# An attention layer with a routed FFN: sorted tokens in 32 dense tiles and seven single-expert units, in place of 39 padded tiles

## The diff under test

The sorted tokens are laid out without padding, in 32 tiles. A tile's dense part (4 blocks) uses the experts e and e+1 of its first token's group e, and the two halves are no longer accumulated together: the results stand side by side in PSUM, and VectorE adds each to `y_sb` under a mask per row (first expert where the row's group is e, second where it is at most e+1). What rows of later groups still need comes from seven "extra" units, one for each border between groups, which run ahead of the 32 tiles: unit f takes the tile in which group f+1 begins and computes expert f+2 alone (W1 block, Relu, W2 block), reading the weights straight from the table. Their masked sums, with bias and what the unit before it left in the same tile, are stored to DRAM as `init_rows`, beside the eight pair biases. Each of the 32 tiles first gathers its initial `y_sb` rows from there with one more indirect DMA. So there are 32 x 4 + 7 x 2 = 142 blocks of matmuls, and still 39 row gathers and transposes. The steps' times change too: units from step 7 every 2.6 steps, tiles from step 26.2 every 6.9. Some index arithmetic moves from before the first score to steps 5.7 to 14.05. A store of one zero row and the padding rows of both DRAM tensors go away.

```diff
-FT = NT + (EXP * (P - 1)) // P
+NX = EXP - 1
+FT = NX + NT
...
-EXPERTS_AT = (-40.5, -39.9)
-FIRST_TILES = 3
 TOKENS_AT = -45
 ROWS_AT = (-44, -43.9, -43.8)
+EDGES_AT = -43.7
 INVERT_AT = -40
-Y_ROW_AT = -39
+EXTRAS_AT = 5.7
+GROUPS_AT = (9.05, 11.05, 13.05, 14.05)
+STACKS_BEHIND = 1
 W1_LAST_AT = -47.9
 SMALL_AT = 1.33
 ONES_AT = 3
 FFN_FIRST = 7.0
-FFN_PACE = 6.2
-H1, D0, D1 = 1.01, 3.3, 3.85
-TT = 1.5
+EXTRA_PACE = 2.6
+STATIC_FIRST = 26.2
+FFN_PACE = 6.9
+TX, DX = 2.4, 3.2
+PAIR_AT = (16, 17, 18)
+INIT_AHEAD = 1
+H1, D0, D1 = 1.5, 3.3, 4.5
...
     t = FFN_FIRST
-    for f in range(FT):
-        at(LOADS_AT[f] if f < len(LOADS_AT) else t - 6, "load_tile", f)
+    for f in range(NX):
+        at(LOADS_AT[f] if f < len(LOADS_AT) else t - 6, "load_x", f)
+        at(t - TX, "turn_tile", f)
+        at(t, "hidden", f, 0)
+        at(t + DX, "down", f)
+        at(t + DX + 0.05, "store_z", f)
+        t += EXTRA_PACE
+    t = STATIC_FIRST
+    for f in range(NX, FT):
+        at(t - 6, "load_x", f)
+        at(PAIR_AT[f - NX] if f - NX < WB else t - 6, "load_pair", f)
+        at(t - INIT_AHEAD, "load_y_init", f)
...
-                elif kind == "load_tile":
+                elif kind == "store_b2":
+                    sp.wait_ge(table_ready, 1)
+                    sp.dma_start(init_rows[0:EXP, :].rearrange("(a e) d -> a e d", a=1),
+                                 tab[0:1, 0:EXP, T_B2:T_B2 + D]).then_inc(b2_stored, 16)
+                elif kind == "store_z":
                     f = s[1]
-                    if f == 0:
+                    sp.wait_ge(z_ready, f + 1)
+                    sp.dma_start(init_rows[EXP + P * f:EXP + P * (f + 1), :], z[:, f % 2, :]).then_inc(z_stored[f % 2], 16)
+                elif kind == "load_pair":
+                    tile = s[1] - NX
+                    if tile == 0:
                         sp.wait_ge(texp_ready, 1)
                         sp.wait_ge(expert_loaded, 16 * 3)
                         sp.wait_ge(table_ready, 1)
-                    if f == FIRST_TILES:
-                        sp.wait_ge(texp_ready, 2)
-                    if f >= WB:
-                        sp.wait_ge(y_ready, f - WB + 1)
-                    e = sp.value_load(texp[0:1, f:f + 1], min_val=0, max_val=EXP - 1)
-                    sp.dma_start(pair[:, f % WB, :], table[:, bass.ds(e * TW, PW)]).then_inc(pair_loaded[f % WB], 16)
+                    if tile >= WB:
+                        sp.wait_ge(y_ready, tile - WB + 1)
+                    e = sp.value_load(texp[0:1, tile:tile + 1], min_val=0, max_val=EXP - 1)
+                    sp.dma_start(pair[:, tile % WB, :], table[:, bass.ds(e * TW, PW)]).then_inc(pair_loaded[tile % WB], 16)
...
+                elif kind == "load_y_init":
+                    tile = s[1] - NX
+                    if tile == 0:
+                        pool.wait_ge(init_row_ready, 1)
+                        pool.wait_ge(b2_stored, 16)
+                        for i in range(2):
+                            pool.wait_ge(z_stored[i], 16 * len(range(i, NX, 2)))
+                    if tile >= YB:
+                        pool.wait_ge(y_stored[tile % YB], 16 * (tile // YB))
+                    pool.indirect_dma_start(
+                        y_sb[:, tile % YB, :], None, init_rows,
+                        bass.IndirectOffsetOnAxis(ap=init_row[:, tile:tile + 1], axis=0)).then_inc(y_init[tile % YB], 16)
                 elif kind == "store_tile":
                     f = s[1]
-                    if f == 0:
-                        pool.wait_ge(y_row_ready, 1)
-                    pool.wait_ge(gate_ready, f + 1)
+                    tile = f - NX
+                    pool.wait_ge(gate_ready, tile + 1)
                     pool.indirect_dma_start(
-                        y_rows, bass.IndirectOffsetOnAxis(ap=y_row[:, f:f + 1], axis=0),
-                        y_sb[:, f % YB, :], None).then_inc(y_stored[f % YB], 16)
+                        y_rows, bass.IndirectOffsetOnAxis(ap=inverse[:, f:f + 1], axis=0),
+                        y_sb[:, tile % YB, :], None).then_inc(y_stored[tile % YB], 16)
...
-                link(v.tensor_scalar(tile_base[:, :], shared[:, EXP:2 * EXP], P - 1.0, None, ALU.add))
-                link(v.tensor_copy(full_i, tile_base[:, :]))
-                link(v.tensor_scalar(full_i, full_i, 7, None, ALU.logical_shift_right))
-                link(v.tensor_copy(tiles_of[:, :], full_i))
-                link(v.tensor_tensor_scan(tile_end[:, :], tiles_of[:, :], zeros[:, 0:EXP], 0.0, ALU.add, ALU.add))
-                link(v.tensor_tensor(tile_base[:, :], tile_end[:, :], tiles_of[:, :], ALU.subtract))
-                v.scalar_tensor_tensor(base[:, :], tile_base[:, :], float(P), shared[:, 0:EXP],
-                                       ALU.mult, ALU.add).then_inc(counts_read, 1)
+                link(v.tensor_tensor_scan(group_end[:, :], shared[:, EXP:2 * EXP], zeros[:, 0:EXP], 0.0, ALU.add, ALU.add))
+                link(v.tensor_tensor(group_first, group_end[:, :], shared[:, EXP:2 * EXP], ALU.subtract))
+                v.tensor_tensor(base[:, :], group_first, shared[:, 0:EXP], ALU.add).then_inc(counts_read, 1)
...
+            def find_extras():
+
+                firsts = group_first[:, 1:EXP]
+                dve.wait_ge(place_ready, 1)
+                link(v.tensor_scalar(place_x, edge_tile[:, :], float(P), place[:, 1, 0:1], ALU.mult, ALU.add))
+                link(v.tensor_tensor(reached_x, place_x.unsqueeze(2).to_broadcast([P, NX, NX]),
+                                     firsts.unsqueeze(1).to_broadcast([P, NX, NX]), ALU.is_ge))
+                link(v.tensor_reduce(group_x, reached_x, AX.X, ALU.add))
+                v.tensor_tensor(same_tile[:, 1:NX], edge_tile[:, 1:NX], edge_tile[:, 0:NX - 1], ALU.is_equal)
+                link(v.tensor_tensor(group_x, group_x, iota[:, 1:EXP], ALU.subtract))
+                link(v.scalar_tensor_tensor(of_edge[:, :], group_x, 0.0, inside[:, :], ALU.is_equal, ALU.mult))
+                link(v.scalar_tensor_tensor(uses_extra[:, :], group_x, 1.0, inside[:, :], ALU.is_equal, ALU.mult))
+                link(v.tensor_tensor(uses_extra[:, :], uses_extra[:, :], of_edge[:, :], ALU.add))
+
+            def find_groups(part):
+
+                firsts = group_first[:, 1:EXP]
+                if part == 0:
+                    link(v.tensor_tensor(reached, place[:, :, :].unsqueeze(3).to_broadcast([P, 3, NT, NX]),
+                                         firsts.unsqueeze(1).unsqueeze(1).to_broadcast([P, 3, NT, NX]), ALU.is_ge))
+                elif part == 1:
+                    link(v.tensor_reduce(group, reached, AX.X, ALU.add))
+                    v.tensor_copy(texp[:, :], group[:, 0, :]).then_inc(texp_ready, 1)
+                elif part == 2:
+                    link(v.tensor_tensor(above, group[:, 1, :], group[:, 0, :], ALU.subtract))
+                    v.tensor_scalar(first_expert[:, :], above, 0.0, None, ALU.is_equal)
+                    v.tensor_scalar(second_expert[:, :], above, 1.0, None, ALU.is_le)
+                    link(v.tensor_scalar(z_row, group[:, 2, :], float(P), place[:, 1, 0:1], ALU.mult, ALU.add))
+                elif part == 3:
+                    link(v.scalar_tensor_tensor(z_row, z_row, float(EXP - P), group[:, 1, :], ALU.add, ALU.subtract))
+                    link(v.scalar_tensor_tensor(z_row, above, 0.0, z_row, ALU.is_gt, ALU.mult))
+                    v.tensor_tensor(init_row[:, :], z_row, group[:, 1, :], ALU.add).then_inc(init_row_ready, 1)
...
+                elif kind == "down" and s[1] < NX:
                     f = s[1]
+                    o = (f + 1) * TW + T_B2
+                    if f == 0:
+                        dve.wait_ge(table_ready, 1)
+                    if f >= 2:
+                        dve.wait_ge(z_stored[f % 2], 16 * (f // 2))
+                    link(v.tensor_scalar(z[:, f % 2, :], table[:, o:o + D], of_edge[:, f:f + 1], None, ALU.mult))
+                    if f >= 1:
+                        dve.wait_ge(z_ready, f)
+                        link(v.scalar_tensor_tensor(z[:, f % 2, :], z[:, (f - 1) % 2, :], same_tile[:, f:f + 1],
+                                                    z[:, f % 2, :], ALU.mult, ALU.add))
                     dve.wait_ge(shared_filled, fills[s])
-                    if f >= 2:
-                        dve.wait_ge(shared_filled, fills[("down", f - 2)])
-                    for c in range(FC):
-                        last = v.tensor_scalar(hT[:, f % 2, FC + c, :], shared[:, c * P:(c + 1) * P],
-                                               pair[:, f % WB, TW + T_B1 + c:TW + T_B1 + c + 1], 0.0,
-                                               ALU.add, ALU.max)
-                    last.then_inc(hid_ready[1], 1)
+                    v.scalar_tensor_tensor(z[:, f % 2, :], shared[:, 0:D], uses_extra[:, f:f + 1], z[:, f % 2, :],
+                                           ALU.mult, ALU.add).then_inc(z_ready, 1)
```

(105 more changed lines are left out.)

99 lines of the change are left out of this document (52 added, 47 removed).

## The computation

```python
def _L0_ffn_ref(x, W1, b1, W2, b2):          # x: the normalised input, 4096 tokens of 128
    x_flat = x.reshape(-1, d)
    h = jnp.mod(x_flat[:, :TOP_K].sum(axis=1).astype(jnp.int32), E)
    sel = jnp.stack([h, jnp.mod(h + 1, E)], axis=1)     # experts h and h+1 of 8
    def step(acc, params):
        e, W1e, b1e, W2e, b2e = params                  # 128x512 and 512x128 each
        w = jnp.any(sel == e, axis=1).astype(x.dtype) / TOP_K
        y = jnp.maximum(x_flat @ W1e + b1e, 0.0) @ W2e + b2e
        return (acc + w[:, None] * y, None)
...
x = L0_attn_hidden_states                    # 8 x 512 x 128
xn = _layernorm(x, axis=-1)
s = _L0_attn_ref(xn, ...)                    # 8 heads of 16, softmax, layer norm, Wo
g = _silu(_L0_ffn_ref(xn, ...))
return x + s * g
```

## Where the time went without the edit

| | before |
|---|---|
| median of 3 runs | 439.44 us (438.9 to 439.56) |
| the profiled execution, its own time | 439.29 us |
| span of its trace | 437.3 us |
| mean granted clock | 0.982 |
| TensorE matmul busy | 399.8 us (91%) |
| VectorE busy | 287.2 us (66%) |
| ScalarE busy | 268.1 us (61%) |
| GpSimd busy | 129.6 us (30%) |
| chain of waits: TensorE | 72% of the span |

### One profiled run, no edit

One profiled execution on the slowest core, in us unless ns is written; L12 is line 12 of the kernel. 1 busy time (PEld: TensorE's weight loads), 2 busy tenths in 40 slices (PEclk: granted clock), 3 DMA queues, 4 the chain that ended last, 5 costly groups with the idle time before them and its releaser, 6 DMA issues.

```text
span 437.3 us, 8669 instructions
## 1 busy us (share of the span) xinstructions
PE 399.8 (91%) x2687; PEld 260.1 (59%) x2688; DVE 287.2 (66%) x757; ACT 268.1 (61%) x682; POOL 129.6 (30%) x160
## 2 busy tenths in 40 slices
PE   3884989999999999999999999899999999999982
PEld 1342777565665757666766767666666666765311
DVE  6795776655575656766586667666576657665863
ACT  3670437665666866566766667476665777666780
POOL 6732022331133411342235113261441312221101
PEclk9996899999999999999999999999999999999997
DMA  7997461335205430262304440154434040306730
GB/s 272 327 290 267 112 211 65 125 83 173 92 14 194 139 135 13 91 218 92 132 21 138 141 177 20 63 163 135 136 104 157 20 184 12 124 13 206 243 120 24
DMA packets 36803, 57.34 MB, mean 131 GB/s; under 512 B 6349, under 2 KB 24375, under 8 KB 36761
## 3 DMA queue, kind: packets, MB, share of 16 engines
q1 hardware_dynamic: 33635, 51.53, 35.3%
q0 software_dynamic: 2496, 5.12, 4.2%
q10 hardware_dynamic: 630, 0.16, 0.2%
HBM read 14.02 MB, written 6.75 MB: 47 GB/s over the span
## 4 chain that ended last, share of the span: by engine, by line
PE 72%; DVE 7%; issue 6%; DMA 5%; POOL 3%; ACT 3%; SPq 2%; POOLq 0%; ACTq 0%; DVEq 0%
PE ring L1231 15%; PE ring L1246 14%; PE pv_bank L1174 12%; PE score L1136 11%; PE exp L1161 10%; PE ring L1098 2%; DMA pair<-table 2%; DVE neg_max L894 2%; PE ring L1182 2%; PE ring L1123 1%; PE ring L1200 1%; DVE stats L853 1%; DMA qs<-max_rows 1%; POOL rstd L576 1%; PE ring L1222 1%
## 5 line engine op out<-in xcount | busy, mean ns | idle before, releaser
L894 DVE TENSOR_REDUCE neg_max<-score 128x1 f32<-128x512 f32 x256 | 172.1, 686 | 80.7 <-PE score L1136 80.1
L713 ACT ACTIVATE hT<-ring,pair 128x128 f32<-128x128 f32 x312 | 89.8, 382 | 48.4 <-PE ring L1231 48.0
L617 POOL DMA_INDIRECT y_rows<-y_sb,y_row x39 | 39.4, 1010 | 214.5 <-DVE y_sb L1023 214.5
L1136 PE MATMUL score<-ks,qs 96*128 96x512 bf16 x256 | 98.1, 387 | 3.9 <-DVE neg_max L894 3.4
L1161 PE MATMUL exp<-qs,ks 99*128 99x512 bf16 x244 | 91.8, 380 | 3.7 <-ACT xin L691 2.4
L1231 PEld LDWEIGHTS ring<-xsT,pair 128*128 128x128 f32 x624 | 81.0, 195 | 23.3 <-issue 14.9
L691 ACT ACTIVATE probs<-exp 128x512 f32<-128x512 f32 x124 | 72.9, 616 | 34.5 <-PE exp L1161 34.2
L1231 PE MATMUL ring<-xsT,pair 128*128 128x128 f32 x624 | 86.4, 282 | 5.3 <-issue 4.0
L691 ACT ACTIVATE xin<-exp 128x512 f32<-128x512 f32 x120 | 70.3, 610 | 32.8 <-PE exp L1161 32.2
L1246 PEld LDWEIGHTS ring<-w_sb,hT 128*128 128x128 f32 x624 | 79.0, 191 | 9.7 <-issue 4.3
L1246 PE MATMUL ring<-w_sb,hT 128*128 x624 | 82.9, 277 | 0.4 <-ACT hT L713 0.4
(11 more groups left out here) (162 smaller groups left out, 343.8 us busy)
## 6 DMA issues: line engine op xcount, KB each, us to landing
pair<-table SPq DMA_DIRECT2D x39, 580.0 KB, 3.4
qs<-parts SPq DMA_DIRECT2D x42, 128.0 KB, 2.8
ks<-parts SPq DMA_DIRECT2D x42, 128.0 KB, 3.7
w_sb<-in_L_ffn_W_dram SPq DMA_DIRECT2D x9, 256.0 KB, 6.4
xin<-_attn_hidden_states_dram SPq DMA_DIRECT2D x8, 256.0 KB, 5.5
table<-in_L_ffn_W_dram SPq DMA_DIRECT2D x2, 1024.0 KB, 9.4
xn_rows<-xn SPq DMA_DIRECT2D x8, 256.0 KB
table<-_attn_hidden_states_dram SPq DMA_DIRECT2D x8, 256.0 KB, 4.4
```

The source lines that it names most:

```text
L617: pool.indirect_dma_start(y_rows, bass.IndirectOffsetOnAxis(ap=y_row[:, f:f + 1], axis=0), y_sb[:, f % YB, :], None).then_inc(y_stored[f % ...
L713: last = a.activation(hT[:, f % 2, FC * j + c, :], shared[:, c * P:(c + 1) * P], ACT.Relu, bias=pair[:, f % WB, o:o + 1])
L894: v.tensor_reduce(neg_max[:, b % 2, col:col + 1], score_bank[n % 2][:, :], AX.X, ALU.max, negate=True).then_inc(max_taken, 1)
L1136: t.matmul(score_bank[n % 2][:, :], qs[0:MAX_ROW, b % STK, hh, c * P:(c + 1) * P], ks[0:MAX_ROW, b % STK, hh, :], start=True, stop=True).t ...
```

## Timing with the edit

Run time went down by 1.5%.

The changed kernel takes 432.53 us (median of 4 runs, 431.33 to 432.72) against 439.17 us before, measured beside it: a ratio of 0.9845, with a 95% interval of 0.9814 to 0.9876. That is 6.6 us less, inside the stated range of 421 to 434 us and 4.5 us above the forecast of 428.

What follows compares the result with a forecast made beforehand. The prediction took TensorE to bound the long middle stretch. Its sum was 439.4 - 13.3 + 3 = about 429 us, stated as 428 us because the early loss may be partly hidden, with a range of 421 to 434 us.

Steps and rivals of the forecast that it cites:

- TensorE bounds the middle: Long middle stretch: TensorE, busy 87.82 of 90 us, sets the time; 14 of 156 blocks fewer at 0.95 us give 13.3 us.
- Relus, tanhs and the added gathers count nothing: Fewer Relus and tanhs on ScalarE and added row gathers on GpSimd lie beside TensorE's path: 0 us.
- The early stretch loses about 3 us net: Before exps begin: some 10 us more VectorE work, about half taken by idle time, less 2 us credit; about 3 us lost.
- the credit of 2 us: Early stretch: two chain pieces behind weight-pair loads, 4.74 and 4.59 us, go; both together credited with 2 us.
- The rival, the masked sums and their stores hold VectorE up by 15 us: Before the dense stretch: chained sums, waiting for stores behind twelve operand copies, delay scores 15 us: 441 us; slower given 0.06.

## Review

### Why the prediction was right in direction, and 4.5 us too low

**The main cause.** The time fell from 439.17 to 432.53 us because TensorE has 15 blocks of eight float32 matmuls less in the dense stretch, from the first exp matmul to the last transpose of the maxima, where it is busy 97% of the time. That stretch went from 346.46 to 333.13 us, 0.889 us for each block. With 15 blocks of matmuls run twice, and nothing else put back, it took 346.29 us and the kernel 444.33 us instead of 432.53. About half of the 13.3 us was lost again, at the start (4.2 us) and at the end (2.1 us).

**TensorE bounds the middle.** Right. The block was priced at 0.95 us, between the chain of waits (0.89) and the busy time (1.11), for 14 blocks, 13.3 us in all. The size is right by two errors that cancel: the price was that of the chain, 0.89 us, and 15 blocks left the dense stretch, because one more than before is done ahead of it.

**Relus, tanhs and the added gathers count nothing.** Right for Relus and tanhs: the blocks alone, put back, brought the stretch to within 0.2 us of its old length. As they stand the gathers cost that stretch nothing that shows, but they aren't free to grow: with 16 of them repeated, each behind the landing of the first, the stretch was 11.4 us longer.

**The early stretch loses about 3 us net.** It lost 4.2 us, from 62.72 to 66.92 us at the first exp matmul. The sum behind it was 10 us more of VectorE work, of which idle time takes half, less 2 us for weight-pair copies no longer waited for. VectorE was rightly named: from 45 to 55 us it was busy 9.69 of 10 us where it had been busy 7.61, and index operations done twice delayed the first exp matmul by 3.7 us. But both terms were mis-sized. From 36 us to the first exp matmul VectorE's work grew by 6.0 us, from 17.77 to 23.79, as only five of the seven units' sums lie there, and idle time took 1.8 us of it. And the credit of 2 us was no credit: the first block of matmuls started at 42.07 us before, when its pair copy had landed, and at 42.92 us without one, and the second copy had been waited for only behind the first exp matmul.

The sum also left out a second limit, SyncE's queue. The three first pair copies had moved ahead of the copy of the maxima, which the first exp matmul needs. VectorE had the maxima ready 4.2 us later than before, and the queue issued the copy another 2.1 us later, at 64.18 us in place of 57.95. The two limits end within half a microsecond of each other: TensorE waited 0.4 us for the copy when all else that the first exp matmul needs was done. With the queue freed alone (the pair copies behind the maxima, and no wait for a sum's store) the kernel took 432.38 us, with the three masked operations of a unit cut to one 432.51, with both 429.01. The Trainium skill, "DMA: Bandwidth & Descriptors", section "Anatomy of one DMA — SWDGE (gpsimd) path", says that "any semaphore wait happens on the issuing sequencer before dispatch". This case's queue agrees: from 42.0 us on it issued nothing until the first unit's sum was there at 49.2 us, and then it worked through twelve operand copies, stores and pair copies in order, and the maxima, ready at 62.1 us, waited 2.1 us for their turn.

**The rival, the masked sums and their stores hold VectorE up by 15 us.** The mechanism was there in small. Ahead of the first exp matmul VectorE waited 0.64 us for a store in the changed kernel, and 1.47 us once the sums were shortened; with no such wait and the queue freed the early stretch was 0.95 us shorter.

**What the prediction left out.** The end of the program: 6.6 us pass from VectorE's last operation to the end of the span, where it had been 4.5. These 2.1 us, the 1.2 us that the early stretch lost beyond the 3 forecast, and the 1.1 us that the forecast of 428 took off its own sum of 429.1 because the loss might be partly hidden, make 4.4 of the 4.5 us between forecast and result. The sum is good to about 1 us only: in the profiled execution the rest of the last part was 0.7 us shorter than before, and that execution was 1.2 us under the median. The close is longer because GpSimd's closing instruction, with whose end it ends, lasts 9.58 us where it lasted 7.54. Why that is so stays open. It went with the count of indirect DMAs in no simple way (7.54 us with 78, 9.58 with 103, 2.31 with 119), and what sets it wasn't separated; the kernel with 119 had 16 of its gathers repeated.

### What to carry to other kernels

Where one engine is busy 97% of a stretch in a fixed order, price removed work by what it takes in the chain of waits, times the pieces that leave that very stretch: 0.889 us a block by the traces, 0.88 by the run that put them back. Where a change adds work to a stretch that fills a pipeline, look at each queue in it as well as at the busiest engine: two limits that end together hide each other, and only taking both away shows either (432.38 and 432.51 us alone, 429.01 together). A DMA that the next stage needs should stand ahead of those that are needed later, even where the bytes are few; here that paid once VectorE's work was shortened too. And before a shift of an event by half a microsecond is read, look at how far it moves between kernels that are equal up to it: here by 0.8 us, nearly all of it from one gather ahead of the stretch.

### What was unexpected of the hardware

The end of a program isn't free: GpSimd's closing instruction took 7.54, 9.58 and 2.31 us in kernels with 78, 103 and 119 indirect DMAs, the same to 2 ns in all seven profiled kernels with 103. With 7.54 and 9.58 us the span ended with it, 0.2 us later; with 2.31 us it ended with the landing of the output.

Taking work away can cost clock. With three masked operations of a unit cut to one, TensorE was idle more between 59 and 66 us (busy 2.43 of 4 us from 62 to 66, where the changed kernel has 3.57), and from 66 to 70.4 us its granted clock was 0.61, a mix of 1.2 and 2.4 GHz, against 1.00; a block there took 1.92 us in place of 1.05. The dense stretch behind it was 1.6 us longer than in the changed kernel. Each kernel was profiled once, but of the eight traces of the changed kernel and its variants the clock fell at this place in two, this one and the one with the units' W2 blocks cut to a quarter: there TensorE had been busy 2.06 and 2.32 of the last 4 us ahead of the first exp matmul, in the six others 3.32 to 3.50. The Trainium skill, "TensorE: Matmul & The Clock Gate", section "What's actually happening", says that "the default state is throttled, and activity releases the throttle"; this trace agrees, as the clock fell behind the emptier stretch and was back at 1.00 from 70.4 us on, after 4.03 busy of 4.4 us.
